# A new order of the turn on every engine, and 64-wide alternating row blocks for the output projection and the second layer

**Profiler page.** The page is one execution under the profiler, slowest core; times in us unless marked ns, Lnnn a source line. Parts: engine busy times, 40 slices in busy tenths (PEclk is TensorE's granted clock), DMA queues, the critical chain, the costliest instruction groups (busy, mean ns, idle before and its releaser), DMA issues.

```text
span 4896.4 us, 143648 instructions
## 1 busy us (share of the span) xinstructions
PE 4780.1 (98%) x52484; PEld 3694.7 (75%) x52484; DVE 3612.3 (74%) x9383; ACT 3009.0 (61%) x6016; POOL 2273.3 (46%) x2444
## 2 busy tenths in 40 slices
PE   6999999999999999999999999999999999999998
PEld 4777777777777777777777777777777777777776
DVE  7777777777777777777777777777777777777775
ACT  3666666666666666666666666666666666666665
POOL 2444444444444444444444444544454445444544
PEclk9999999999999999999999999999999999999999
DMA  1111111111111111111111111111111111111110
GB/s 45 27 31 27 27 26 32 27 27 26 32 27 27 26 32 26 28 26 32 26 28 26 32 26 27 27 32 26 27 27 32 26 27 27 31 26 27 27 31 13
DMA packets 233620, 137.59 MB, mean 28 GB/s; under 512 B 183595, under 2 KB 233499, under 8 KB 233596
## 3 DMA queue, kind: packets, MB, share of 16 engines
q1 hardware_dynamic: 230744, 135.68, 11.7%
q10 hardware_dynamic: 2852, 1.58, 0.1%
HBM read 40.80 MB, written 19.27 MB: 12 GB/s over the span
## 4 chain that ended last, share of the span: by engine, by line
PE 66%; ACT 13%; DVE 7%; DMA 6%; SPq 4%; issue 4%; DVEq 0%; ACTq 0%; POOL 0%; POOLq 0%
PE mm L479 20%; PE mm L380 13%; PE ps_s L417 12%; ACT vd L616 9%; DMA kd<-k 6%; PE mm L453 6%; PE mm L444 5%; PE mm L428 5%; SPq L306 4%; ACT hT L672 3%; PE mm L387 3%; DVE prob L785 2%; DVE prob L776 2%; DVE rowmax L783 2%; PE mm L402 2%
## 5 line engine op out<-in xcount | busy, mean ns | idle before, releaser
L479 PE MATMUL mm<-w2s,hT 128*112 128x96 f32 x12288 | 1298.2, 262 | 3.0 <-ACT yb L616 2.9
L479 PEld LDWEIGHTS mm<-w2s,hT 128*112 128x112 f32 x12288 | 1258.1, 178 | 48.2 <-issue 39.6
L993 POOL TENSOR_TENSOR ve<-mv,eps 112x4 f32<-112x4 f32 x256 | 146.4, 572 | 1997.2 <-DVE mv L747 1997.1
L672 ACT ACTIVATE hT<-mm,drop 128x392 f32<-128x392 f32 x1536 | 825.9, 588 | 200.1 <-PE mm L380 189.1
L1004 POOL TENSOR_TENSOR biased<-yb,b2s 112x384 f32<-112x384 f32 x512 | 550.6, 1075 | 505.1 <-ACT yb L616 505.1
L616 ACT ACTIVATE yb<-mm 112x384 f32<-112x384 f32 x512 | 251.6, 491 | 832.0 <-PE mm L479 832.0
L616 ACT ACTIVATE probT<-mm 128x392 f32<-128x392 f32 (+1 forms) x1024 | 369.5, 413 | 612.1 <-PE mm L428 612.1
L776 DVE SCALAR_TENSOR_TENSOR prob<-ps_s,score_scale,bias 128x392 f32<-128x392 f32 (+1 forms) x1024 | 488.2, 518 | 315.0 <-PE ps_s L417 308.1
L417 PE MATMUL ps_s<-kd,q 128*64 128x196 f32 x6144 | 625.8, 337 | 22.5 <-DMA kd<-k 11.2
L1014 POOL TENSOR_TENSOR acc<-acc,weighted 112x384 f32<-112x384 f32 x512 | 626.5, 1224 | 40.1
L380 PE MATMUL mm<-tT_high,w_high 97*128 97x392 f16 x1536 | 517.2, 337 | 44.0 <-ACT vd L616 42.3
(11 more groups left out here) (126 smaller groups left out, 8327.9 us busy)
## 6 DMA issues: line engine op xcount, KB each, us to landing
kd<-k SPq DMA_DIRECT2D x512, 147.0 KB, 2.9
x_in<-in_x SPq DMA_DIRECT2D x384, 42.0 KB
xr<-in_x SPq DMA_DIRECT2D x384, 42.0 KB
out<-acc SPq DMA_DIRECT2D x384, 42.0 KB
x_in<-in_x SPq DMA_DIRECT2D x128, 21.0 KB
xr<-in_x SPq DMA_DIRECT2D x128, 21.0 KB
out<-acc SPq DMA_DIRECT2D x128, 21.0 KB
w1s<-in_w ACTq DMA_DIRECT2D x1, 576.0 KB
```

What stands on the lines that cost most here:

```text
L479: ins = nc.tensor.matmul(ps_h[0:TP, t * C:(t + 1) * C], hT[:, e * EC + j, t * TP:(t + 1) * TP], w2s[:, e * EC + j, :], start=(j == 0), sto ...
L672: done(u, f"up{n}", nc.scalar.activation(hT[:, n, 0:T], ps[:, 0:T], ACT.Gelu, scale=drop[:, 1:2]))
```

**Old kernel.**

| | before |
|---|---|
| median of 3 runs | 4895.53 us (4894.38 to 4896.74) |
| profiled execution | 4898.15 us, span 4896.4 us |
| PE busy | 4780.1 us (98%) |
| DVE busy | 3612.3 us (74%) |
| ACT busy | 3009.0 us (61%) |
| POOL busy | 2273.3 us (46%) |
| granted clock of PE | 0.999 |
| one PE turn in the middle of the run, projection to projection | 2408.12 to 2445.83, 37.71 us |
| starts of consecutive 392-column float16 products of the first layer | 0.165 us apart (2407.96, 2408.12) |
| starts of consecutive pairs of 192-column float16 value products | 0.083 us apart (2439.55, 2439.64, 2439.72) |

**Task.**

```python
x = x + attention(layer_norm(x))      # shifted 7x7 windows, 12 heads of 32, 16 images of 56x56 pixels, 96 channels
t = layer_norm(x)
p = softmax(t @ gate_w + gate_b)      # 4 experts, the two best kept and renormalised
x = x + sum_e p_e * (gelu(t @ w1_e + b1_e) @ w2_e + b2_e)   # hidden width 384
# attention: q, k, v = split(x @ w_qkv.T); softmax(q k^T * scale + pos + mask) v; @ w_out.T + b_out
```

**Patch.** Two things change together.

1. `out_project`, `ffn_down` and `gate_scores` no longer multiply a 112-token tile at once: each image row of the tile becomes a product of its own with 64 token columns as weights, the first row to PSUM partitions 0 to 63 and the second to 64 to 127, in alternation. The last tile has one such row. A set of twelve products becomes 21. All token-major tiles grow from 112 to 128 partitions, and the two transposes (`T1`, `T2`) read 128 partitions.
2. The order of the turn is new on every engine: the copies of the values move out of the gelu phase into the attention phase (only the last remains at its start), with the products behind them; three score products and their logits of strip d+3 instead of two stand in the gelu phase; all twelve first-layer products use the four-bank group. The expert sums on POOL are spread over the turn.

```diff
--- before.py
+++ after.py
@@ -63,17 +62,16 @@
 
 
 
-FRONT_BANKS, TAIL_BANKS = (0, 1), (2, 3, 4, 5)
+FRONT_BANKS, TAIL_BANKS = (0, 1), (3, 4, 5, 2)
 BANK_O, BANK_H, BANK_PT = 2, 3, (4, 5)
-FRONT_UPS = 4
 VALUES = [f"v{n}" for n in range(PAIRS)]
 UPS = [f"up{n}" for n in range(UP)]
-PREP = ["T1", "k0", "k1", "k2", "q0", "q1", "q2"] + VALUES
-FRONT = ["y", "T2", "T1", "gate", "k0", "k1", "k2", "q0", "q1", "q2"] + UPS[:FRONT_UPS]
-TAIL = VALUES + UPS[FRONT_UPS:]
-FRONT_LAST = ["y", "T2", "gate"] + UPS[:FRONT_UPS]
+PREP = ["T1", "k0", "k1", "k2", "q0", "v0", "q1", "q2", "v1", "v2", "v3"]
+FRONT = ["y", "T1", "k0", "k1", "k2", "q0", "T2", "v0", "q1", "q2", "gate", "v1", "v2", "v3"]
+TAIL = UPS
+FRONT_LAST = ["y", "T2", "gate"]
 FIRST_TURN = -2
-assert len(FRONT) % 2 == 0 and len(TAIL) % 4 == 0 and len(UPS[FRONT_UPS:]) % 4 == 0
+assert len(FRONT) % 2 == 0 and len(TAIL) % 4 == 0
 
 
 def valid(s):
...
@@ -380,11 +378,16 @@
+            def halves(t):
+
+                return [(odd, (2 * t + odd) * SIDE) for odd in range(2) if 2 * t + odd < WS]
+
             def transpose_tiles(u, name, src, order):
                 ps = take(u, name)
                 for t in range(TILES):
-                    p = TP if t < TILES - 1 else SIDE
-                    ins = nc.tensor.transpose(ps[0:C, t * TP:t * TP + p], src[0:p, t, :], order[0:p, 0:p])
+                    p = 2 * SLOT if t < TILES - 1 else SLOT
+                    ins = nc.tensor.transpose(ps[0:C, t * 2 * SLOT:t * 2 * SLOT + p], src[0:p, t, :],
+                                              order[0:p, 0:p])
                 filled(u, name, ins)
 
@@ -450,16 +453,21 @@
                 ps = take(u, "y")
                 for t in range(TILES):
                     for c in range(CHUNKS):
-                        ins = nc.tensor.matmul(ps[0:TP, t * C:(t + 1) * C], oT[:, c, t * TP:(t + 1) * TP],
-                                               wo[:, c, :], start=(c == 0), stop=(c == CHUNKS - 1))
+                        for odd, at in halves(t):
+                            ins = nc.tensor.matmul(ps[SLOT * odd:SLOT * odd + SLOT, t * C:(t + 1) * C],
+                                                   oT[:, c, at:at + SLOT], wo[:, c, :],
+                                                   start=(c == 0), stop=(c == CHUNKS - 1))
                 filled(u, "y", ins)
 
             def gate_scores(u):
                 copied(pe, u, "T2")
                 ps = take(u, "gate")
                 for t in range(TILES):
-                    ins = product(ps[0:TP, t * E:(t + 1) * E], lambda n: tT[n][:, t * TP:(t + 1) * TP],
-                                  lambda n: gw_hl[n][:, :])
+                    for n, (w, x) in enumerate(((0, 0), (0, 1), (1, 0))):
+                        for odd, at in halves(t):
+                            ins = nc.tensor.matmul(ps[SLOT * odd:SLOT * odd + SLOT, t * E:(t + 1) * E],
+                                                   tT[x][:, at:at + SLOT], gw_hl[w][:, :],
+                                                   start=n == 0, stop=n == 2)
                 filled(u, "gate", ins)
 
             def ffn_up(u, ns):
@@ -476,9 +484,10 @@
                     pe.wait_ge(yb_done, s * E + e)
                 for t in range(TILES):
                     for j in range(EC):
-                        ins = nc.tensor.matmul(ps_h[0:TP, t * C:(t + 1) * C],
-                                               hT[:, e * EC + j, t * TP:(t + 1) * TP], w2s[:, e * EC + j, :],
-                                               start=(j == 0), stop=(j == EC - 1))
+                        for odd, at in halves(t):
+                            ins = nc.tensor.matmul(ps_h[SLOT * odd:SLOT * odd + SLOT, t * C:(t + 1) * C],
+                                                   hT[:, e * EC + j, at:at + SLOT], w2s[:, e * EC + j, :],
+                                                   start=(j == 0), stop=(j == EC - 1))
...
@@ -513,14 +522,16 @@
 
             nc.tensor.transpose(ps_o[0:N, 0:128], posr[:, :], ident[:, :]).then_inc(turned_pos, 1)
             pe.wait_ge(halved, 1)
-            keys(u, range(CHUNKS))
-            queries(u, range(CHUNKS))
-            for n in range(PAIRS):
+            keys(u, (0, 1, 2))
+            queries(u, (0,))
+            values(u, 0)
+            queries(u, (1, 2))
+            for n in range(1, PAIRS):
                 values(u, n)
             pe.wait_ge(mirror_step, 1)
             nc.tensor.transpose(ps_h[:, 0:N], posrT[:, :], mirrored[:, :]).then_inc(turned_pos, 1)
             pe.wait_ge(halved, 2)
-            for p in range(2):
+            for p in range(3):
                 scores(u, 0, p)
 
@@ -533,56 +544,55 @@
 
                 if up:
                     out_project(u, d + 1)
+                if prepared:
+                    first_norm(u, d + 3)
                 down(0)
                 if attended:
-                    scores(made, d + 2, 2)
+                    scores(made, d + 2, 3)
+                down(1)
+                if attended:
                     turn_probs(made, d + 2, 0)
-                down(1)
+                if prepared:
+                    keys(u, (0, 1))
                 if attended:
                     attend(made, d + 2, 0)
                     turn_probs(made, d + 2, 1)
-                if up:
-                    second_norm(u, d + 1)
-                if prepared:
-                    first_norm(u, d + 3)
-                if attended:
-                    scores(made, d + 2, 3)
-                down(2)
-                if attended:
-                    attend(made, d + 2, 1)
-                if up:
-                    gate_scores(u)
-                if attended:
-                    turn_probs(made, d + 2, 2)
-                if prepared:
-                    keys(u, (0, 1))
-                if attended:
-                    attend(made, d + 2, 2)
                 if prepared:
                     keys(u, (2,))
                     queries(u, (0,))
+                if attended:
+                    attend(made, d + 2, 1)
+                if up:
+                    second_norm(u, d + 1)
+                if prepared:
+                    values(u, 0)
+                down(2)
+                if attended:
+                    turn_probs(made, d + 2, 2)
+                if prepared:
+                    queries(u, (1, 2))
+                if attended:
+                    attend(made, d + 2, 2)
+                if up:
+                    gate_scores(u)
+                if prepared:
+                    values(u, 1)
                 down(3)
                 if attended:
                     turn_probs(made, d + 2, 3)
                 if prepared:
-                    queries(u, (1, 2))
+                    values(u, 2)
+                if up:
+                    ffn_up(u, (0,))
                 if attended:
                     attend(made, d + 2, 3)
-                if up:
-                    ffn_up(u, (0,))
-                if prepared:
-                    scores(u, d + 3, 0)
-                for n in range(PAIRS):
-                    if up and n + 1 < FRONT_UPS:
-                        ffn_up(u, (n + 1,))
-                    if prepared:
-                        values(u, n)
-                if up:
-                    ffn_up(u, range(FRONT_UPS, (FRONT_UPS + UP) // 2))
-                if prepared:
-                    scores(u, d + 3, 1)
-                if up:
-                    ffn_up(u, range((FRONT_UPS + UP) // 2, UP))
+                if prepared:
+                    values(u, 3)
+                for p, ns in enumerate(((1, 2), (3, 4, 5), (6, 7, 8), (9, 10, 11))):
+                    if up:
+                        ffn_up(u, ns)
+                    if prepared and p < 3:
+                        scores(u, d + 3, p)
 
             turns(pe, turn)
             for e in range(E):
...
@@ -691,45 +712,47 @@
 
                 if attended:
                     exponentials(d + 2, 0)
+                if prepared:
+                    xT_copy(u)
+                if attended:
                     exponentials(d + 2, 1)
+                    exponentials(d + 2, 2)
                 down(0)
+                down(1)
                 if attended:
                     probT_copy(d + 2, 0)
-                down(1)
-                if attended:
+                if prepared:
+                    chunk_copies(u, "k", k, (0, 1))
+                if attended:
+                    exponentials(d + 2, 3)
                     probT_copy(d + 2, 1)
-                if up:
-                    tT_copy(u)
-                if attended:
-                    exponentials(d + 2, 2)
-                if prepared:
-                    xT_copy(u)
-                down(2)
-                if attended:
-                    probT_copy(d + 2, 2)
-                if prepared:
-                    chunk_copies(u, "k", k, (0, 1))
-                if up:
-                    gate_exponentials(u, d + 1)
-                if attended:
```

(130 more changed lines are left out.)

43 lines of the change are left out of this document (16 added, 27 removed).

**Estimate beforehand.** The prediction took TensorE (PE) to bound the kernel: 4896 us, less 165 for gelu-phase stall, plus 50 for the 64-wide rows and wider transposes, gave about 4780 us, range 4640 to 4880.

**Outcome.** The edit cost 1.8% of the run time.

The kernel after takes 4985.23 us (median of 4 runs, 4984.92 to 4986.96) against 4895.48 us before: ratio 1.0184, 95% interval 1.0166 to 1.0202. It is slower by 90 us, outside the predicted range. The profiled run has a span of 4983.6 us; PE is busy for 4603.2 us, 92% of it where it was 98%, and its mean granted clock is 0.966 where it was 0.999.

What follows compares the result with a forecast made beforehand.

Steps and rivals of the forecast that it cites:

- That TensorE bounds the kernel, and its products fill 35.7 of 37.7 us: Whole turn: TensorE sets the time, with 25.4 us of products in the attention phase and 10.3 in the gelu phase.
- have room: Attention phase: ScalarE and VectorE can take the new drains around the value products; no size given for their part.
- The gelu phase loses 1.3 of its 1.7 us of stall: Gelu phase: ScalarE's load falls to 9.3 us against TensorE's 9.9, so 1.3 of 1.7 us stall is gained.
- the 165 that were counted: Gain from the new order in the gelu phase over the whole run: 128 x 1.3 = 165 us.
- The row blocks change little, 0.4 us a turn more: 64-wide products: 0.05 us more a set, five times a turn; with wider transposes 0.4 us a turn, 50 us in all.
- 2.5 was forecast: One set of 64-wide products: 1.96 us plus three lone products, about 2.5 us, against 2.45 for a 112-wide set.
- The 0.16 to 0.2 us for each of the three lone products: Cost of each 64-wide product without a partner in a set: 0.16 to 0.2 us.
- The interpolation of 0.109 us: Alternating 64-wide products at 96 columns: about 0.109 us each, eighteen a set, between figures at 49 and 196 columns.
- The two figures that were interpolated (0.070 and 0.192): Time per alternating 64-wide product: 0.84/12 = 0.070 us at 49 columns, 1.15/6 = 0.192 at 196.
- the opposite miss: A pair of 64-wide products costs only 0.16 us; a set takes 1.9 us, kernel near 4430 us; no separate chance given.
- The other side that was named: Alternating blocks do not overlap: a set takes 3.4 us, some 600 us more, about 5330 us; chance of slower 0.12.

**Why the prediction was wrong.**

**The main cause.** The kernel became 90 us slower because in its new order VectorE finishes the second norm's tile (the normalised tokens that TensorE transposes for the gate and the first layer) too late. The multiplication that finishes it stands behind a set of logits, an output copy and a set of probabilities, while TensorE's new order wants the tile early. TensorE stands idle for 1.1 and 1.5 us a turn (338 us in all), and in about half of the turns it then drops to its 1.2 GHz level for some microseconds (341 us in all). The first of the two waits is for a copy on ScalarE, but it does not set the pace: with that copy moved forward the kernel still took 4959 us, and the wait for the tile grew from 192 to 303 us. With that one multiplication moved ahead of the output copy and the probabilities the kernel took 4688 us instead of 4985, at a mean granted clock of 0.998 instead of 0.966, and was 4% faster than the kernel before.

**That TensorE bounds the kernel, and its products fill 35.7 of 37.7 us: right for the kernel before, and wrongly carried over.** The prediction said of the attention phase only that ScalarE and VectorE "have room" there. This is the step that failed: it put VectorE's part at nothing, where it costs 338 us of waits and 142 us of low clock. A busy share of 74% is an average; between the projection and the tile's end VectorE is occupied, with no pause over 0.15 us, for 13.4 us of the turn after (2418.29 to 2431.71). The order of its queue in that stretch stood beside the diff, and its durations were in the profile: residual 0.56, two sets of probabilities at 1.8 each, low half 0.55, norm statistics and centring 1.8, logits 2.5, output copy 0.45, probabilities 1.8, multiplication 1.35 (sum 12.6 with no gaps). With 2.4 us for the projection and the step to VectorE ahead of it, the tile is ready 15.0 us after the projection's start at best. TensorE's own products up to the transpose take 13.4 us from the same start (15.95 less 2.57 of waits, in the trace after; with the slower 112-wide sets about 1 us more). So VectorE comes late by these durations, by about 0.6 us with the old sets and 1.6 with the new ones, and this sum was not made. The trace has 15.8 us and not 15.0: some of VectorE's instructions are slower there (see the last section), and there are short gaps.

**The gelu phase loses 1.3 of its 1.7 us of stall: about right for that phase, and less for the whole turn.** After, the stretch from the first layer's first product to the projection holds 10.8 us of work in 11.27, so some 1.2 us are gained there. What the order is worth with its two long waits gone shows between two runs: with the old order and the new row blocks the kernel took 4730 us, and with the new order, the tile's transpose and its copy set behind the third product set of the second layer and one ScalarE copy moved forward it took 4646 us. TensorE is idle for nearly the same time in both (191 and 183 us), so the order brings 84 us, about half of the 165 that were counted; the rest was taken back by small waits and stalls elsewhere.

**The row blocks change little, 0.4 us a turn more: the sign was wrong.** A set takes 2.13 us instead of 2.45, where 2.5 was forecast; five sets give 1.6 us a turn. The starts of the single products show where the forecast was off. The 0.16 to 0.2 us for each of the three lone products was right: they start 0.165 us apart. The interpolation of 0.109 us for each of the other eighteen was too high: a pair of them takes 0.165 us, 0.083 each. Nine pairs and three lone products make 1.98 us, and some 0.15 us at the set's start and end are paid once. The two figures that were interpolated (0.070 and 0.192) were whole sets divided by 12 and by 6 products, so they had such an end in each product; inside those sets a product takes 0.058 and 0.166 us. So the case that was named as the opposite miss, a pair at the price of one product's columns, is what happened. The gate's products fell with them, from 0.64 to about 0.3 us. The row blocks alone, in the old order, took the kernel from 4892 to 4730 us; in the new order they are worth 242 us, 5227 against 4985. The other side that was named, row blocks that do not overlap, did not come about; the loss came from a side that was not named.

**The clock had no term in the sum.** It was at 0.999 before, and the prediction did not ask whether new idle time would change that. In the turn shown TensorE was busy for 1.23 of 3.80 us, the granted clock fell to 0.50 in the second wait and stood there for 6.8 us (2430.7 to 2437.5), and a set of products took 3.87 us instead of 2.13. A mean of 0.966 is 6.8% of the span at half rate, (1 - 0.966) / 0.5, or 341 us with the unrounded mean. Of these, 41 us fell in TensorE's own waits, where they cost nothing; in the other 300 the work took twice its time, which is 150 us. The runs at 0.998 have 8 us of such cost, so about 142 us should go with the low clock. Three runs bear this out. With needless products in both waits, which added 2.5 us of work a turn and left the tile as late as before, the clock stayed at 0.998 and the kernel took 4847 us: 138 us less than without them. With the multiplication moved forward on VectorE it took 297 us less, of which 160 are idle time of TensorE that is gone: 137 are left. With the tile's transpose and one ScalarE copy moved it took 339 us less, of which 197 are idle time: 142 are left. The Trainium skill, "TensorE: Matmul & The Clock Gate", section "HAM oscillation — how this bites in real kernels", counts the cost of throttled time as half of it. By that rule the 341 us give an estimate of 170; the traces agree for the part of it in which TensorE had work.

**The balance**, from 4895 us: row blocks about -245 (1.9 us a turn by distances between starts), gelu phase about -155 (1.2 a turn), waits +338, low clock +138 to +142. That sums to +76 to +80; measured +90. The same terms with the 141 us of waits that were left when the transpose and the copy were moved give -259; measured -249.

**What stays open.** Why the clock falls in some turns and not in others was not looked into beyond this: 2.0 and 2.6 us of waits a turn in two pieces brought it on, and so did 2.4 us in one piece; 1.3 us in one piece did not. That GpSimd's sums, which now run beside VectorE's chain, slow some of its instructions was seen in the trace; how much of the wait this makes was not tested by a run. And with the new order the old sets cost 2.2 us more work a turn than the new ones, where their lengths give 1.9; the 0.3 us have no account.

**What to carry to other kernels.**

When the order of queues changes, write out the queue of each engine from the common start to each meeting point, with durations, and compare the sums; a busy share of the span says nothing about that stretch. Put what another engine will need first, ahead of work that is wanted later: one instruction moved in VectorE's queue was worth 297 us here. And count new idle time of TensorE twice, once as it stands and once for the clock (here 138 to 142 us on top of 338), which a profile shows in the granted clock of the stretch behind the gap.

**What the runs showed of the hardware.**

Short waits were enough for the lower clock. Two waits close together (1.08 and 1.49 us in the turn shown) brought TensorE down to 1.2 GHz. With one ScalarE copy moved forward it was nearly all one wait, of 2.4 us a turn (302.6 / 128), and the clock fell as well, to a mean of 0.972. With 1.3 us a turn, or with more work and no gap, it stayed at 2.4 GHz (0.998).

Two 64-wide products in turn, on the two halves of the output partitions, ran side by side. At 96 float32 columns the trace of the kernel after has each product as two records. The records of a pair start 6 ns apart (in some sets 16 to 24), the next two 83 ns after the first, so a pair takes 0.165 us; a lone 64-wide product takes 0.165 us too, and the 112-wide product that they replace took 0.197 us (records 98 ns apart). So a set gains 9 x 0.032 us on its full tiles and 3 x 0.032 on the tile with a single row, and loses 0.06 us at its ends: 2.13 us instead of 2.45.

VectorE was slower beside GpSimd. The centring of the tile, on two SBUF operands, took 0.558 us before and 1.020 us after, when a GpSimd sum ran at the same time. It is not the taller tile: with the new row blocks and the old order, on 128 partitions too, it took 0.558 us. In the list of VectorE's groups of the kernel after:

```profile
L775 DVE TENSOR_TENSOR that<-x,mv 128x384 f32<-128x384 f32 x128 | 130.6, 1020 | 4.4
L775 DVE TENSOR_TENSOR xhat<-x_in,mv 128x384 f32<-128x384 f32 x128 | 71.4, 558 | 4.4
```

The first overlaps GpSimd's `acc` sum (2423.87 to 2424.87 against 2424.26 to 2425.29); the second, the same operation on a tile of the same shape, comes when GpSimd is idle. The Trainium skill, "GPSIMD Engine Reference", says in its section "Specifications" that GpSimd's SBUF interfaces are shared with VectorE and contend with instructions that have two SBUF inputs. By that rule, the trace agrees: 0.46 us more for this instruction. Two others on the way to the tile, the subtraction and the multiplication on `prob` (two SBUF operands, 0.77 us alone), took 1.06 and 1.05 us beside GpSimd's sums at 2426.98 and 2429.38. Together that is about 1 us of the way to the tile; what would be left of the wait without it was not run.
